# Shared expert in six full blocks, expert 1's split moved between routed tiles, slots ahead of weight differences

### What does this kernel compute?

```python
cw = jnp.zeros((T, E), x.dtype).at[jnp.arange(T)[:, None], idx].add(w)   # 4 picks of 16
h = jax.nn.silu(jnp.einsum('td,edh->teh', xf, w1)) * jnp.einsum('td,edh->teh', xf, w3)
y = jnp.einsum('teh,ehd,te->td', h, w2, cw)
z = jax.nn.silu(xf @ sw1) * (xf @ sw3) @ sw2        # sw1, sw3: (512, 704), sw2: (704, 512)
return (y + z).reshape(b, s, d)
```

### What does the change do?

The 704 rows of the shared expert are taken as one run of six blocks: five of 128, and a last of 64. In the last block the 64 columns of w1 and the 64 of w3 stand side by side in one weight tile of 128 columns; one pass gives both, and ScalarE copies the lower half of the bank to the partitions of the upper. The weights of a block are laid together in the ring in the order of the blocks, so the loads of the shared expert are by block and by expert run, in more transfers. Staging quarters become 1024, 1024, 1152 and 1152 columns. The high and low parts of expert 1, before made at the end of the front, are now made two quarters ahead of the first routed tile and two after it. In the router the slots are computed before the differences of the last two shared pieces, and expert 0's pieces are copied by ScalarE after blocks 0 and 3 instead of after blocks 0 and 1.

```diff
+QUARTER_AT = (0, 1024, 2048, 3200, WCOLS)
 def quarter(q):
-    return slice(q * WCOLS // QUARTERS, (q + 1) * WCOLS // QUARTERS)
+    return slice(QUARTER_AT[q], QUARTER_AT[q + 1])
+SH = NSH * INTER
+SHB = (SH + P - 1) // P
+SH_TAIL = SH - (SHB - 1) * P
+UNIT = KC * P
+SHARED_UNITS = [(0, 0), (0, 1), (0, 2), (1, 0), (1, 1), (1, 2), (2, 2), (2, 0), (2, 1), (3, 0), (3, 1), (3, 2),
+                (4, 0), (4, 1), (4, 2), (5, 0), (5, 2)]
+SHARED_PIECES = {0: QUARTERS, 2: QUARTERS + 1, 3: QUARTERS + 2, 4: 2 * QUARTERS}
+def shared_cols(b, kind, k=0):
+    at = SHARED_UNITS.index((b, kind)) * UNIT + k * P
+    return at // WCOLS, slice(at % WCOLS, at % WCOLS + (UNIT if kind == 2 else P))
+def shared_loads(wexp, staged, slot, q):
...
+        parts = [(kind, b * P, P, 0)] if b < SHB - 1 else [(0, b * P, SH_TAIL, 0), (1, b * P, SH_TAIL, SH_TAIL)]
+        for w, inner, count, to in parts:
+            for e, r, at, size in expert_runs(inner, count, INTER):
+                src = wexp[E + e, :, w * KC * INTER:(w + 1) * KC * INTER].rearrange("p (k i) -> p k i", k=KC)
+                moves.append((by_k[:, :, to + at:to + at + size], src[:, ks, r:r + size]))
...
@@ front, TensorE
-                    if c == 0 and b == 0:
-                        pe.wait_ge(s_wlo, (s + 1) * QUARTERS)
+                    last = q == NB - 1
+                    if c == 0 and q in SHARED_PIECES:
+                        pe.wait_ge(s_wlo, SHARED_PIECES[q])
...
-                    for w, dst, done in ((0, b_u1, s_u1), (1, b_u3, s_u3)):
+                    for w, dst, done in ((0, b_u1, s_u1), (1, b_u3, s_u3))[0:1 if last else 2]:
@@ front, ScalarE
+                        if q == NB - 1:
+                            act.copy(up3[0:rows, :], b_u1[P - rows:P, :])
                         act.activation(gate[0:rows, :], b_u1[0:rows, :], ACT.Silu).then_inc(s_silu, 1)
...
-                        for _ in range(2):
-                            if done < 3 * QUARTERS:
+                        if q in (0, 3):
+                            for _ in range(2):
                                 piece_high(done)
                                 done += 1
                 act.wait_ge(s_y, 1)
                 act.copy(raw[:, 0, :], b_y[0][:, :])
-                act.wait_ge(s_y, TPC)
-                while done < PIECES:
-                    piece_high(done)
-                    done += 1
@@ front, VectorE
                 then(dve.tensor_tensor(place, place, picked, ALU.mult))
-                piece_low(2 * QUARTERS - 2)
-                piece_low(2 * QUARTERS - 1)
...
                 dve.tensor_copy(slots[:, :, :], slot4[:, :, :]).then_inc(s_slots, 1)
+                for i in range(2 * QUARTERS - 2, 2 * QUARTERS + 2):
+                    piece_low(i)
...
                     if m == POOL_BLOCKS:
                         first_tiles()
-                        piece_low(2 * QUARTERS)
-                        piece_low(2 * QUARTERS + 1)
...
                 weights(range(PICK))
-                for i in range(3 * QUARTERS, PIECES):
-                    piece_low(i)
@@ routed_and_close, SyncE and GpSimd
-                        sp.dma_start(staged[:, quarter(q)], t["wexp"][f, :, quarter(q)]).then_inc(st_in[q], 16)
+                        if f < E:
+                            sp.dma_start(staged[:, quarter(q)], t["wexp"][f, :, quarter(q)]).then_inc(st_in[q], 16)
+                            continue
+                        for dst, src in shared_loads(t["wexp"], staged, f - E, q):
+                            sp.dma_start(dst, src).then_inc(st_in[q], 16)
...
-                pool.memset(spare[:, :], 0.0).then_inc(s_w, 2 * QUARTERS)
+                pool.memset(spare[:, :], 0.0).then_inc(s_w, QUARTERS)
@@ routed_and_close, ScalarE (VectorE's one_low and tile likewise)
                 x_high(1)
                 load(2)
+                one_high(0)
+                one_high(1)
                 end = first_of(act, E)
-                with act.Fori(1, end) as g:
...
+                tile(1)
+                one_high(2)
+                one_high(3)
+                with act.Fori(2, end) as g:
+                    tile(g)
@@ late blocks: late_up as up above
+                    if q == NB - 1:
+                        act.wait_ge(c_hlo, m)
+                        act.copy(chid[0:rows, :], b_u1[P - rows:P, :])
                     act.activation(cgate[m % 2][0:rows, :], b_u1[0:rows, :], ACT.Silu).then_inc(c_silu, 1)
```

More of the change, by code:

```diff
@@ L952, in feed_forward @@
         routed_and_close(nc, t, bank, acc, ident, xs, ys, tile_expert, first_tile, needs, raw, x, x_in, slots, pick_w, mv,
-                         rstd, neghalf, stats, ring_hi, ring_lo, staged, s_scat, s_ready, sb, sem)
+                         rstd, neghalf, stats, ring_hi, ring_lo, staged, s_piece, s_scat, s_ready, sb, sem)
+QUARTER_AT = (0, 1024, 2048, 3200, WCOLS)
 def quarter(q):
-    return slice(q * WCOLS // QUARTERS, (q + 1) * WCOLS // QUARTERS)
+    return slice(QUARTER_AT[q], QUARTER_AT[q + 1])
@@ new lines, in shared_rows, with expert_runs @@
+def shared_rows(b, down):
+    return P if b < SHB - 1 else 3 * P // 4 if down else SH_TAIL
+def expert_runs(first, count, step):
+    at = first
+    while at < first + count:
+        e, r = divmod(at, INTER)
+        size = min(first + count - at, INTER - r, step - r % step)
+        yield e, r, at - first, size
+        at += size
+def shared_loads(wexp, staged, slot, q):
+    moves = []
+    lo_, hi_ = (slot * WCOLS + x for x in (QUARTER_AT[q], QUARTER_AT[q + 1]))
+    for u, (b, kind) in enumerate(SHARED_UNITS):
+        first, last = max(lo_, u * UNIT), min(hi_, (u + 1) * UNIT)
+        if first >= last:
+            continue
+        dst = staged[:, first - slot * WCOLS:last - slot * WCOLS]
+        if kind == 2:
+            cols = slice(first - u * UNIT, last - u * UNIT)
+            rows = P if b < SHB - 1 else SH_TAIL
+            for e, r, at, size in expert_runs(b * P, rows, P):
+                w2 = wexp[E + e, r % P:r % P + size, w2_cols(r // P)[0]:w2_cols(r // P)[1]]
+                moves.append((dst[at:at + size, :], w2[:, cols]))
+            for i in range((P - rows) // 32):
+                blank = wexp[E + i, INTER % P:P, w2_cols(HB - 1)[0]:w2_cols(HB - 1)[1]]
+                moves.append((dst[rows + 32 * i:rows + 32 * i + 32, :], blank[:, cols]))
+            continue
+        ks = slice((first - u * UNIT) // P, (last - u * UNIT) // P)
+        by_k = dst.rearrange("p (k i) -> p k i", i=P)
+        parts = [(kind, b * P, P, 0)] if b < SHB - 1 else [(0, b * P, SH_TAIL, 0), (1, b * P, SH_TAIL, SH_TAIL)]
[3 more added lines that the diff above has]
+                moves.append((by_k[:, :, to + at:to + at + size], src[:, ks, r:r + size]))
+    return moves
@@ L960, in three_products, with shared_count @@
+def shared_count(wexp, staged, slot, q):
+    return len(shared_loads(wexp, staged, slot, q))
 def three_products(pe, out, hi_lo_w, hi_lo_x, first, last):
@@ L994, in front @@
           whi, wlo, staged, s_piece, s_scat, s_ready, sb, sem):
-    NB = NSH * HB
+    NB = SHB
     POOL_BLOCKS = 3
@@ L1064, in wait_hlo, with rows_of, loaded @@
                 eng.wait_ge(s_hlo_dve, m - POOL_BLOCKS + 1)
-        def rows_of(m):
-            return hb_rows(m % HB)
+        def rows_of(m, down=False):
+            return shared_rows(m % NB, down)
+        def loaded(slot, q):
+            return 16 * sum(shared_count(t["wexp"], staged, s, q) for s in range(slot + 1))
         def hidden(eng, m):
@@ L1075, in hidden @@
                 eng.tensor_tensor(hid[0:rows, :], gate[0:rows, :], up3[0:rows, :], ALU.mult).then_inc(s_hid_pool, 1)
+            elif m % NB == NB - 1:
+                eng.tensor_tensor(hid[0:rows, :], gate[0:rows, :], up3[0:rows, :], ALU.mult).then_inc(s_hid_dve, 1)
             else:
@@ L1080, in hidden_low @@
         def hidden_low(eng, m):
-            rows = rows_of(m)
+            rows = rows_of(m, True)
             wait_hid(eng, m)
@@ L1094, in load_piece @@
                     q = i % QUARTERS
-                    sp.dma_start(staged[:, quarter(q)], t["wexp"][e, :, quarter(q)]).then_inc(s_piece[q], 16)
+                    if i < 2 * QUARTERS:
+                        for dst, src in shared_loads(t["wexp"], staged, i // QUARTERS, q):
+                            sp.dma_start(dst, src).then_inc(s_piece[q], 16)
+                    else:
+                        sp.dma_start(staged[:, quarter(q)], t["wexp"][e, :, quarter(q)]).then_inc(s_piece[q], 16)
                 sp.dma_start(gateT[:, :, :], t["gateT"].rearrange("(k p) e -> p k e", p=P)).then_inc(g_in, 16)
@@ L1146, in up @@
                     m = c * NB + q
-                    s, b = divmod(q, HB)
-                    rows = hb_rows(b)
-                    if c == 0 and b == 0:
-                        pe.wait_ge(s_wlo, (s + 1) * QUARTERS)
+                    last = q == NB - 1
+                    if c == 0 and q in SHARED_PIECES:
```

(101 more changed lines are left out.)

### Where does the old version spend its time?

One profiled execution on the slowest core, in us unless ns is written; L12 is line 12 of the kernel. 1 busy time (PEld: TensorE's weight loads), 2 busy tenths in 40 slices (PEclk: granted clock), 3 DMA queues, 4 the chain that ended last, 5 costly groups with the idle time before them and its releaser, 6 DMA issues. The chain is left out here.

```text
span 2203.0 us, 43689 instructions
## 1 busy us (share of the span) xinstructions
PE 2129.9 (97%) x13185; PEld 1948.7 (88%) x13186; DVE 1452.4 (66%) x4594; ACT 1191.5 (54%) x3951; POOL 1356.2 (62%) x1956
## 2 busy tenths in 40 slices
PE   6799999999999999999999999798999999999997
PEld 3799999999999999999999999656999999999776
DVE  5688888888888888888888888665222222222665
ACT  2567767667667667667667666652333333323222
POOL 2697667667667667667667676415752026894760
PEclk9999999999999999999999999998999999999999
DMA  5600350000000000000000000036663235673561
GB/s 155 215 23 20 131 182 21 4 23 21 4 23 20 4 23 15 9 23 16 9 23 16 8 2 1 13 114 239 232 218 112 81 119 170 204 227 118 172 178 39
DMA packets 88027, 177.51 MB, mean 81 GB/s; under 512 B 11616, under 2 KB 40992, under 8 KB 87712
## 3 DMA queue, kind: packets, MB, share of 16 engines
q1 hardware_dynamic: 54224, 100.92, 14.4%
q10 hardware_dynamic: 23328, 40.73, 5.5%
q0 software_dynamic: 10288, 33.58, 4.6%
HBM read 108.06 MB, written 67.13 MB: 80 GB/s over the span
## 5 line engine op out<-in xcount | busy, mean ns | idle before, releaser
L963 PE MATMUL bank<-whi,xT_lo 128*128 128x384 f32 x1024 | 366.8, 358 | 4.3 <-PEq L182 3.2
L965 PE MATMUL bank<-whi,xT_hi 128*128 128x384 f32 x1024 | 345.3, 337 | 0.0
L964 PE MATMUL bank<-wlo,xT_hi 128*128 128x384 f32 x1024 | 345.1, 337 | 0.0
L812 POOL TENSOR_TENSOR cross<-nat,rope_tables 128x128 f32<-128x128 f32 x256 | 111.6, 436 | 363.7 <-DVE nat L661 363.7
L738 ACT COPY probT<-bank 128x128 f32<-128x128 f32 (+3 forms) x256 | 109.4, 427 | 301.5 <-PE bank L573 301.3
L1830 DVE TENSOR_TENSOR shlo<-bank,shhi 128x256 fp32r<-128x256 f32 x76 | 32.3, 425 | 275.9 <-ACT shhi L1753 275.9
L674 DVE SCALAR_TENSOR_TENSOR prob<-taken,prob 128x32 f32<-128x32 f32 (+15 forms) x256 | 205.5, 803 | 0.9 <-ACT prob L749 0.8
L963 PE MATMUL bank<-ring_hi,xslo 128*128 128x352 f32 x600 | 200.6, 334 | 1.5 <-DVE xslo L1824 1.5
L963 PEld LDWEIGHTS bank<-whi,xT_lo 128*128 128x128 f32 x1024 | 193.4, 189 | 5.0 <-issue 3.5
L747 ACT ACTIVATE prob<-prob,nbias,rstd 128x256 f32<-128x256 f32 (+1 forms) x256 | 152.1, 594 | 79.6 <-DVE nbias L654 74.4
L965 PE MATMUL bank<-ring_hi,xshi 128*128 128x352 f32 x600 | 194.4, 324 | 0.0
(11 more groups left out here) (285 smaller groups left out, 6367.0 us busy)
## 6 DMA issues: line engine op xcount, KB each, us to landing
staged<-in_wexp SPq DMA_DIRECT2D x80, 544.0 KB, 4.0
slots_in<-zeros SPq DMA_DIRECT2D x41, 512.0 KB, 6.6
xslot<-slots_in ACTq DMA_DIRECT2D x76, 256.0 KB, 2.7
slots_out<-yslot ACTq DMA_DIRECT2D x76, 256.0 KB, 2.2
wraw<-in_wh SPq DMA_DIRECT2D x16, 768.0 KB, 4.2
slots_out<-zeros SPq DMA_DIRECT2D x9, 512.0 KB, 6.4
acc<-in_x SPq DMA_DIRECT2D x4, 1024.0 KB, 11.9
wo<-in_Wo SPq DMA_DIRECT2D x16, 256.0 KB, 2.6
```

What stands on the lines that cost most here:

```text
L812: pool.tensor_tensor(cross[:, :, :], nat[:, a.two, :, 0:2 * ROT], sin, ALU.mult).then_inc(s_mult, 1)
L963: pe.matmul(out, wl_, xh_, start=first, stop=False)
L964: pe.matmul(out, wh_, xl_, start=False, stop=False)
L965: return pe.matmul(out, wh_, xh_, start=False, stop=last)
```

### What were the times without the change?

| | |
|---|---|
| median of 3 runs | 2208.17 us (2205.92 to 2208.23) |
| the profiled execution | 2204.76 us |
| its span in the trace | 2203.0 us |
| mean granted TensorE clock | 0.990 |
| TensorE matmul busy | 2129.9 us (97%) |
| VectorE busy | 1452.4 us (66%) |
| GpSimd busy | 1356.2 us (62%) |
| ScalarE busy | 1191.5 us (54%) |

### What did the forecast say?

TensorE was taken to set the pace once routed tiles run, copies and weight staging in the front before; 6 (late stage) + 7.5 (front) + 2 (second tile's load) = 15.5 us less, so 2193 us, range 2186 to 2202.

### Did it help?

Faster: a run takes 0.59% less time than it did.

The changed kernel takes 2193.94 us (2192.49 to 2195.22, 4 runs) against 2207.70 us (2205.92 to 2208.23, 4 runs): a ratio of 0.9941, 95% interval 0.9929 to 0.9953, or 13.8 us less. The profiled execution took 2195.05 us, its span 2193.2 us, 9.8 us less than the span before.

The account below looks back on a forecast made before the run.

Parts of the forecast that it names:

- The late stage: Late chunks: 36 dropped matmuls save 8.0 us, less a guessed 2 us for new waits, so 6 us remain.
- The scatter 6 us earlier: Front: without ScalarE's 9.78 us wait and VectorE's two differences ahead of the slots, the scatter starts about 6 us earlier.
- the whole front: Front up to the first routed tile: scatter and first tile's load become the limit, about 7.5 us earlier in all.
- The split of expert 1 out of the front's end: End of the front: expert 1's copies and differences, 1515.19 to 1521.29, move between first tiles; part of the 7.5 us.
- The second tile's load: Early routed tiles: this load took 8.50 us beside expert 2's load, which now comes later, worth about 2 us.
- The way to slower: Front: shared weights in 512-byte rows keep ScalarE waiting at eight pieces, losing 39 us, about 2232 us; chance of slower 0.06.

### Why the prediction came out at the right time, and where its steps missed

The forecast was 2193 us in a range of 2186 to 2202; the time is 2193.94 us, from 2207.70. The gain has three parts that were seen in runs, and a fourth change that brought nothing. The largest is fewer matmuls in the late stage: with the 36 run again the kernel took 2198.97 us, 5.0 us more. The order of the pieces in the front: with it alone put back, 2196.84 us, 2.9 us more. Weight columns that start at multiples of 128: with shifted starts, 2196.60 us, 2.7 us more. The split of expert 1 out of the front: with it alone put back, 2192.12 us, so nothing. The three add to 10.6 us of 13.8. The kernel before, timed again beside these runs, took 2206.57 and 2206.80 us; by the ratios to it the three are 6.0, 4.4 and 2.4 us, so each is good to a microsecond or two. The front's own 12 dropped matmuls were not run by themselves. The sum of the prediction was near by errors that cancelled.

**The late stage, 8.0 us for 36 dropped matmuls less 2 for new waits: near in sum, but not in its terms.** The traces show 6.2 us from the last routed tile to the end. But the 36 matmuls are worth 4.9 of their 8.2 us, not 6: VectorE's sums of picked rows, which had run beside the longer last block, now end after its SiLU, and the first late chunk gains 0.6 us from the matmuls where the second gains 2.7. That VectorE would have less to hide behind was foreseen; the 2 us guessed for it were 3.3, since the last chunk loses 1.1 us as well, where ScalarE normalizes a tile ahead of the last block. The other 2 us of the late gain are the faster pace of the up-projections, 0.695 to 0.681 us for three products, which the prediction did not see. The last chunk gives 0.8 of that back: ScalarE's added copy and the SiLU, 0.6 us each, now come behind all products of the last block there, where the SiLU ran beside the second product before. The 0.222 us per matmul was also a mean with short transposes in it: 36 matmuls between two SiLUs took 8.32 us, 0.231 each.

**The scatter 6 us earlier: the right wait, but the wrong size and the wrong path.** The prediction took away two things ahead of the scatter of the first picks, ScalarE's wait of 9.78 us for a piece of expert 0 and VectorE's two differences ahead of the slots. Only the first counted. The two differences had filled VectorE's wait for TensorE's counts of picks; without them it waits 1.74 us there. Behind that wait four small additions took 1.79 us where they had taken 0.81, with GpSimd at an addition of its own beside them. So the slots come 58.6 us after the front's start where they came 58.2 before. The scatter starts 2.3 us earlier by the same measure, not 6, and its last piece goes out no earlier: 83.1 us after the front's start, 82.8 before.

The wait was worth more than its scatter, as it also held TensorE, which the prediction did not count: TensorE stood for 4.20 us, and then ran at a granted clock of 0.53 from 1486 to 1490 us. In the changed kernel it is done with the front 83.3 us after the front's start instead of 88.4. With the old order of the pieces alone put back it stands for 5.06 us again and is done at 87.7, so most of that goes with the wait. In the kernel before, TensorE's blocks and the split of expert 1 behind them ended last, and not the scatter: the first tile's load went out at 89.2 us, 6.7 us ahead of the tile's first copy at 95.9, where 3.6 us lie between the two in the changed kernel. In the changed kernel this load ends last, as the prediction said. It goes out at 85.9 us, as the last piece of the scatter landed earlier, and the first copy comes at 89.5. That is 6.5 us for the whole front where 7.5 were forecast, in good part by luck.

**The split of expert 1 out of the front's end, where it took 6.1 us: worth next to nothing.** In the changed kernel TensorE is done and waits 5.04 us for the first tile's load, and the copies and differences nearly fit in that wait: put back, they end at 1514.3 us and the first tile starts at 1514.6, 1.5 us later than in the changed kernel from the front's start on, and the early tiles make that up. So 5.0 of the front's 6.5 us are there with the split in its old place. A term that is taken off a chain is worth only what the next limit leaves; the prediction named that limit, the scatter and the load, and yet held the moved split to be part of the gain.

**The second tile's load, 2 us: false.** That load did get quick, but the 2.2 MB of expert 2 go out when expert 1's last difference is done, at 1531.6 us, just ahead of the fourth tile's load, which took 7.41 us. From the first tile to the fifth the changed kernel loses 2.0 us; in the trace with the last block's products twice, alike up to there, it gains 0.3. So the 2 us did not come, and whether anything was lost is not settled. With expert 2's load cut to 64 columns a quarter the tile loads took 4.0 us at most and the kernel 2191.16 us, 2.8 us less. The burst had been moved, not taken away. The Trainium skill says, under "Issuing engines are not separate DMA queues" in "DMA: Bandwidth & Descriptors", that transfers started by different engines run on the same 16 DMA engines and interleave. The trace agrees: ScalarE's load of the fourth tile took 7.41 us beside SyncE's weights, and the tile loads between 1523 and 1545 us took 3.4 us (median) with the weights cut.

**The way to slower did not come.** The shared pieces in 512-byte rows did not hold up ScalarE: its first wait for one was 1.16 us before and 0.48 after.

Left open: the two traces differ by 9.8 us and the medians by 13.8. Attention, which the change does not touch, ended between 1424.1 and 1427.9 us in the traces of the changed kernel and its five variants, and at 1426.8 and 1429.2 in the two of the kernel before. Whether that is spread or a side effect of the change was not settled.

### What carries over to other kernels?

Before counting a removed wait, look for what fills or follows it: the differences here filled a wait for counts, and the split of expert 1 fitted ahead of a load. Look too at every engine that the wait held: here TensorE's 4.20 us and its slower clock behind ScalarE's wait counted, and the scatter's earlier start did not. When a burst of loads is moved, find the small load that it will meet at its new place. When the bounding engine loses work, the work of its neighbours in the same stretch does not shrink, so take the gain stretch by stretch.

### What did the runs show of the hardware?

The pace of back-to-back matmuls of 512 columns in fp32 changed with where the 128 weight columns start in the row: three products took 0.680 to 0.683 us with all starts at multiples of 128 columns (512 bytes), and 0.691 to 0.703 us with starts at 0, 96, 64 and 32 columns past one for the four k. The first k is slow too, though its own start is the same. The same shift in the changed kernel cost 2.0 us in the traces of the late chunks and 2.7 us of its time; rounding the starts down in the kernel before brought 1.2 us. The duration in the rows of the weight loads was 188 ns in both, so the rows of the loads don't show it.

VectorE's four additions of 16 columns, ahead of the slots, took 1.79 to 1.81 us in the five traces in which GpSimd ran an addition of its own at that time, and 0.80 to 0.81 us in the three in which GpSimd was idle. No run put this to a test of its own.
